# First attention stage of a decoder layer: transfers held in order, key and value weights by chunk halves, and a new order of projections around the scores

## The chip, the cores and the metric

The program runs on all 8 cores of one Trainium2 chip, one batch element on each core, with no exchange between the cores. Each core has TensorE (PE, matmuls and transposes), VectorE (DVE), ScalarE (ACT), GpSimd (POOL), SyncE (SP, which issues nearly all transfers) and 16 DMA engines. The metric is the device time in microseconds of the slowest core.

## What is computed

x is (8, 128, 512), so one core has 128 tokens of 512 features. Three sublayers follow each other, each added to its input and normalized:

```python
# 1. self attention: 32 query heads of 16, 8 key/value heads, rope, causal mask
q, k, v = x @ Wq, x @ Wk, x @ Wv             # 512x512, 512x128, 512x128
q, k = rope(q), rope(k)
a = softmax(mask(q @ k.T / sqrt(16))) @ v
x = layernorm(x + a @ Wo)                    # Wo 512x512
# 2. cross attention: keys and values from [context, x]; 32 heads of 128, 4 kv heads
h = concat(ctx, x)                           # 128 + 128 rows
q, k, v = x @ Wq2, h @ Wk2, h @ Wv2          # 512x4096, 512x512, 512x512
x = layernorm(x + softmax(q @ k.T / sqrt(128)) @ v @ Wo2)   # Wo2 4096x512
# 3. mixture of LoRA experts, the best 2 of 8
x = layernorm(x + x @ base.T + bias + 2 * sum_e w_e * (x @ A_e.T) @ B_e.T)
```

## The kernel before

All orders are written out by hand: each engine has one instruction stream, and streams meet at semaphores alone. The change lies in the first stage (self attention, the first 33 us) and in four matmuls at the very end.

**Transfers.** SP issues everything in one go without a wait, in this order (L284 to L308): xt (x transposed, 256 KB), the first part of Wq (wq_in[0], columns 0 to 255, chunks 0 and 1 of four chunks of 128 rows), the small rope table, the second part (wq_in[1], same columns, chunks 2 and 3), Wk (the first 128 columns of wkv, L292), the other two parts of Wq (columns 256 to 511), Wv (L293), the context cx_raw, and then the stream of 1 MB weight blocks of stage 2: block 0 (cross keys, in two halves), block 1 (cross values) with wo (Wo of stage 1) behind it, block 2 and on. From the fifth block, SP waits until POOL has split the block that held the buffer.

**Self attention on PE** (L647 to L683) runs: six matmuls that nobody reads (warm_up), the mask of waves 0 to 2 (masked), q's first half (project_q(0), two pairs of chunks with add_x between), k (project_k, L415), the transposes of q's first half, the first two chunks of q's second half (project_q(1, (0, 1))), the mask of wave 3, the transposes of k's first half (transpose_k(0)), the scores of waves 0 to 3 (L466), transpose_k(1), the other two chunks of q's second half, v (project_v, L422), then transposes of probabilities alternating with the scores of waves 4 to 7. There are 8 waves of four heads. A wave's path is: scores on PE, negated_maximum on DVE, exponentials on ACT, transpose_probs on PE, probs_copy on ACT or DVE, weigh_values on PE. Four banks hold scores, so the mask of wave 4 waits for the exponentials of wave 0, and so on.

**DVE** (L1121 on): rope_q(0) when q's first half is ready, rope_k (all of k, five operations), maxima of waves 0 and 1, rope_q(1), maximum 2, the scaled copy of q's second half (queries_scaled(1)), maximum 3, probs_copy(1).

**ACT** (L880 on): the scaled copy of q's first half, two copies of transposed k (keys_in_blocks), exponentials(0), the copy of v (values_in_blocks), exponentials(1), probs_copy(0), exponentials(2) and (3).

**POOL** waits for cx_raw, splits the context and blocks 0 and 1 by itself, and then subtracts for every later piece of 128x512 (L351), once ACT has made the high part.

**The end** (L744 to L751): the LoRA term goes into both halves of the last product, then std_copied and bias_set are waited for, then the bias term goes into both halves; ff_ready counts the halves for bn_stats on DVE (L1028).

## Time and profile before

| | us |
|---|---|
| median of 3 runs | 140.32 (139.2 to 140.97) |
| the profiled execution, its own time | 139.99 |
| its span on the slowest core (core 1) | 138.2 |
| spans of the other cores | 136.0 to 138.0 |
| PE busy, POOL busy, ACT busy | 128.0, 106.2, 93.7 |
| chain that ended last | PE 84%, DMA 6%, DVE 4%, ACT 2% |

The span is from a core's first to its last instruction; the 1.8 us between span and time lie around it. The chain that ended last is followed back from the last instruction to whatever released each step; its shares say which engine the time hangs on.

### The profile page before, as it was taken

How to read it: one execution, taken by the hardware profiler on the slowest of the kernel's cores; microseconds unless marked ns; L12 is line 12 of the kernel's file. 1: busy time of each engine (PE TensorE's matmuls, PEld its weight loads, DVE VectorE, ACT ScalarE, POOL GpSimd, SP SyncE). 2: the span in 40 equal slices, each digit the busy share in tenths (PEclk: the TensorE clock that was granted, in tenths of full speed). 3: DMA queues.
4: the chain of work that ended last, by engine and by line, in shares of the span. 5: the costliest groups of instructions: out<-in, count | busy, mean ns of one | idle time of the engine just before them, and what ended most of it. 6: DMA issues, size and time to landing. Idle time of an engine off the chain costs nothing.

```text
span 138.2 us, 2495 instructions; the slowest of 8 cores (136.0 to 138.2 us)
## 1 busy us (share of the span) xinstructions
PE 128.0 (93%) x846; PEld 103.9 (75%) x846; DVE 85.9 (62%) x203; ACT 93.7 (68%) x229; POOL 106.2 (77%) x109
## 2 busy tenths in 40 slices
PE   7848989999999999999999999999999999999940
PEld 1436846675888888898898899888999888865820
DVE  0024678855622447968767867788887987437752
ACT  4002498785788799999789787999986444235251
POOL 7001999989998699999999999999999999700000
PEclk9999999999999999999999999999999999999998
DMA  4799999977282573574583484376365000000002
GB/s 118 133 257 373 299 320 346 322 266 206 114 287 92 228 285 90 237 273 130 209 294 142 171 304 171 140 299 228 121 265 164 0 0 0 0 0 5 0 0 76
DMA packets 5538, 24.06 MB, mean 174 GB/s; under 512 B 659, under 2 KB 1939, under 8 KB 3094
## 3 DMA queue, kind: packets, MB, share of 16 engines
q1 hardware_dynamic: 5382, 23.77, 50.5%
q8 instruction: 7, 0.11, 0.4%
q10 hardware_dynamic: 144, 0.13, 0.3%
q14 instruction: 5, 0.04, 0.1%
HBM read 23.64 MB, written 0.26 MB: 173 GB/s over the span
## 4 chain that ended last, share of the span: by engine, by line
PE 84%; DMA 6%; DVE 4%; ACT 2%; SPq 1%; issue 1%; DVEq 0%
PE bank L386 57%; PE bank L377 12%; DMA wkv<-in_wkv 6%; PE bank L486 3%; PE bank L739 3%; PE bank L466 2%; PE bank L513 2%; PE bank L410 1%; DVE stats L1028 1%; PE bank L732 1%; PE bank L418 1%; PE bank L455 1%; DVE share_of L1019 1%; PE bank L427 1%; PE bank L745 1%
## 5 line engine op out<-in xcount | busy, mean ns | idle before, releaser
L351 POOL TENSOR_TENSOR wl<-raw,wh 128x512 fp32r<-128x512 f32 x72 | 90.3, 1296 | 2.9 <-ACT wh L758 2.2
L758 ACT ACTIVATE wh<-raw 128x512 fp32r<-128x512 f32 x64 | 35.5, 632 | 0.5 <-PE bank L386 0.5
L758 ACT ACTIVATE xpth<-bank 128x512 fp32r<-128x512 f32 x16 | 9.6, 600 | 13.2 <-PE bank L377 13.2
L386 PE MATMUL bank<-wh,xtl 128*128 128x512 f32 x40 | 17.0, 426 | 0.0
L386 PE MATMUL bank<-wh,xth 128*128 128x512 f32 x40 | 15.8, 394 | 0.0
L386 PE MATMUL bank<-wl,xth 128*128 128x512 f32 x40 | 15.7, 393 | 0.0
L1103 DVE TENSOR_SCALAR xp<-bank,xsum 128x256 f32<-128x256 f32 x32 | 14.0, 480 | 0.6
L851 ACT ACTIVATE bank<-bank,xmax 128x256 f32<-128x256 f32 x32 | 14.3, 450 | 0.0
L965 DVE TENSOR_TENSOR xptl<-bank,xpth 128x512 fp32r<-128x512 f32 x16 | 11.0, 688 | 4.5 <-ACT xpth L758 4.4
L1094 DVE TENSOR_REDUCE xmax<-bank 128x2 f32<-128x512 f32 x16 | 11.0, 686 | 3.7 <-PE bank L386 3.7
L386 PE MATMUL bank<-wl,xoh 128*128 128x512 f32 x32 | 13.0, 408 | 0.0
L386 PE MATMUL bank<-wh,xoh 128*128 128x512 f32 x32 | 12.5, 391 | 0.0
L1115 DVE CAST xoh<-bank 128x256 fp32r<-128x256 f32 x16 | 6.8, 423 | 6.7 <-PE bank L386 6.5
L386 PE MATMUL bank<-wh,xol 128*128 128x512 f32 x32 | 10.5, 390 | 0.0
L377 PE MATMUL bank<-ident,xp 128*128 128x128 f32 x64 | 9.6, 273 | 0.0
L386 PE MATMUL bank<-kh,xql 128*128 128x256 f32 x32 | 9.5, 297 | 0.0
L792 ACT ACTIVATE probs<-bank,smax 128x128 f32<-128x128 f32 x32 | 9.1, 388 | 0.1
L386 PE MATMUL bank<-kh,xqh 128*128 128x256 f32 x32 | 9.1, 284 | 0.0
L386 PE MATMUL bank<-kl,xqh 128*128 128x256 f32 x32 | 9.0, 283 | 0.0
L386 PEld LDWEIGHTS bank<-wh,xth 128*128 128x128 f32 x40 | 7.5, 188 | 1.8
L386 PEld LDWEIGHTS bank<-wl,xth 128*128 128x128 f32 x40 | 7.6, 189 | 1.1
L386 PE MATMUL bank<-xpth,vh 128*128 128x256 f32 x32 | 8.4, 283 | 0.0
(154 smaller groups left out, 277.1 us busy)
## 6 DMA issues: line engine op xcount, KB each, us to landing
raw<-in_stream SPq DMA_DIRECT2D x18, 1024.0 KB, 5.7
wq<-in_wq SPq DMA_DIRECT2D x4, 256.0 KB, 6.9
raw<-in_stream SPq DMA_DIRECT2D x2, 512.0 KB, 9.9
wo<-in_wo SPq DMA_DIRECT2D x1, 1024.0 KB, 16.3
raw<-in_lora SPq DMA_DIRECT2D x1, 528.0 KB, 3.4
wkv<-in_wkv SPq DMA_DIRECT2D x2, 256.0 KB, 8.1
xt<-in_xt SPq DMA_DIRECT2D x1, 256.0 KB, 3.0
cx_raw<-in_context SPq DMA_DIRECT2D x1, 256.0 KB, 8.3
```

What stands on the lines that cost most here:

```text
L351: pool.tensor_tensor(piece(wl, n, j), piece(raw, n, j), piece(wh, n, j).bitcast(F32), ALU.subtract).then_inc(w_split, 1)
L377: last = pe.transpose(dst[:, j * P:(j + 1) * P], s, ident[:])
L386: mm = pe.matmul(o, l, r, start=(first and i == 0), stop=(last and i == len(ops) - 1), skip_group_check=True)
L486: mm = pe.matmul(o[quad * QUAD:(quad + 1) * QUAD, 0:T], stationary(w, (1 - e) * HD), pt[:, w % 4, i, :], start=(e == 0), stop=(e == 1), sk ...
L739: pe.matmul(FFB[a][:, 0:D // 2], x2t[:, c, :], base_rows(c)[:, HALVES[a]], start=(c == 0), stop=False, skip_group_check=True)
L758: return act.activation(o, i, ACT.Copy, scale=scale)
L792: last = act.activation(probs[:, g % 2, i, :], SC[g % len(SC)][:, i * T:(i + 1) * T], ACT.Exp, bias=smax[:, g % len(SC), i:i + 1])
L851: last = act.activation(s, s, ACT.Exp, bias=xmax[:, u % 2, j:j + 1], accum_out=xsum[:, u % 2, 0, j:j + 1])
L965: return dve.tensor_tensor(o, whole, high.bitcast(F32), ALU.subtract)
L1094: dve.tensor_reduce(xmax[:, u % 2, :], XS[u % 2][:, :].rearrange("p (j k) -> p j k", j=2), AX_X, ALU.max, negate=True).then_inc(xmax_set, 1)
L1103: last = dve.tensor_scalar(xp[:, u % 2, j, :], XS[u % 2][:, j * KEYS:(j + 1) * KEYS], xsum[:, u % 2, 1, j:j + 1], None, ALU.mult)
L1115: dve.tensor_copy(xoh[:, u % OUT_SLOTS], XO[:, 0:2 * T]).then_inc(xo_hi, 1)
```

## The change

- SP issues xt, the first part of Wq, the table, the second part of Wq, and the first half of wkv (chunks 0 and 1, keys and values together, 256 KB). Then it waits for a transfer to land before each further issue: wq_in[0] before the second half of wkv, wq_in[1] before the third part of Wq, wkv_in[0] before the fourth, wkv_in[1] before cx_raw and all that follows.
- wo is issued between the two halves of block 1, and POOL waits for the first half of block 1 by a semaphore of its own.
- project_k is split at the chunk halves; rope_k is done by halves of the heads, with transpose_k(half) waiting for its half alone. The banks of transposed k swap.
- On PE, q's second half (all four chunks) stands behind transpose_k(1). project_v waits for one copy of transposed k instead of two; transpose_probs(0) waits for the second. masked((4, 5)) moves ahead of transpose_probs(1), transpose_q(1) behind it. Two more unread matmuls stand ahead of q's first half.
- On DVE, maximum 2 moves ahead of rope_q(1), maximum 3 ahead of queries_scaled(1).
- At the end, each half gets its LoRA and bias term before the other half starts.

```diff
--- before.py
+++ after.py
@@ -122,8 +122,8 @@
         wkv = sbuf("wkv", [P, C, 2 * KD], F32, sa)
         wo = sbuf("wo", [P, C, D], F32, sa)
         xt = sbuf("xt", [P, C, T], F32, sa)
-        rot1 = sbuf("rot1", [P, 3, H // 2, HD], F32, sa)
-        rot2 = sbuf("rot2", [P, 3, H // 2, HD], F32, sa)
+        rot1 = sbuf("rot1", [P, 4, H // 2, HD], F32, sa)
+        rot2 = sbuf("rot2", [P, 4, H // 2, HD], F32, sa)
         qrot = sbuf("qrot", [P, 2, D // 2], F32, sa)
         kpad = sbuf("kpad", [P, 2, 2, NS // 2, 2, HD], F32, sa)
         qt = sbuf("qt", [P, C, T], F32, sa)
@@ -175,10 +175,10 @@
         made, consts_in, wo_in, cx_in = (
             sem(n) for n in ("made", "consts_in", "wo_in", "cx_in"))
-        wk_in, wv_in = sem("wk_in"), sem("wv_in")
+        wkv_in = [sem(f"wkv_in{half}") for half in range(2)]
         wq_in = [sem(f"wq_in{part}") for part in range(4)]
         raw_in = [sem(f"raw_in{s}") for s in range(RAWS)]
-        first_keys_in = sem("first_keys_in")
+        first_keys_in, first_values_in = sem("first_keys_in"), sem("first_values_in")
         bias_in, stored = sem("bias_in"), sem("stored")
         w_hi, w_hi_pool, w_split = sem("w_hi"), sem("w_hi_pool"), sem("w_split")
         xt_landed, k_ready, v_ready, q_ready = (sem(n) for n in ("xt_landed", "k_ready", "v_ready", "q_ready"))
@@ -209,7 +209,7 @@
         block = ctx.enter_context(nc.Block())
-        QB, KEYB, VALB, QTB, KTB = bank[0:2], bank[6], bank[0], (bank[5], bank[1]), (bank[6], bank[0])
+        QB, KEYB, VALB, QTB, KTB = bank[0:2], bank[6], bank[0], (bank[5], bank[1]), (bank[0], bank[6])
         SC, WO_ACC = bank[2:6], bank[7]
         KB, VB, KXB, X1B = (bank[4], bank[0]), bank[1], bank[2], (bank[3], bank[5])
         XS, XPT, XO, XQT, XQ, XY = bank[0:2], bank[2:4], bank[4], bank[5], bank[6], bank[7]
@@ -281,16 +281,27 @@
         @block.sync
         def _(sp):
+            def query_weights(a, half):
+                chunks = slice(half * C // 2, (half + 1) * C // 2)
+                sp.dma_start(wq[:, a, chunks, :], sa_wq[a, :, chunks, :]).then_inc(wq_in[2 * a + half], 16)
+            def key_value_weights(half):
+                chunks = slice(half * C // 2, (half + 1) * C // 2)
+                sp.dma_start(wkv[:, chunks, :], sa_wkv[:, chunks, :]).then_inc(wkv_in[half], 16)
             sp.dma_start(xt[:], xt_in).then_inc(xt_landed, 16)
-            for a in range(2):
-                for half in range(2):
-                    chunks = slice(half * C // 2, (half + 1) * C // 2)
-                    sp.dma_start(wq[:, a, chunks, :], sa_wq[a, :, chunks, :]).then_inc(wq_in[2 * a + half], 16)
-                    if (a, half) == (0, 0):
-                        sp.dma_start(consts[:], table).then_inc(consts_in, 16)
-                if a == 0:
-                    sp.dma_start(wkv[:, :, 0:KD], sa_wkv[:, :, 0:KD]).then_inc(wk_in, 16)
-            sp.dma_start(wkv[:, :, KD:2 * KD], sa_wkv[:, :, KD:2 * KD]).then_inc(wv_in, 16)
+            query_weights(0, 0)
+            sp.dma_start(consts[:], table).then_inc(consts_in, 16)
+            query_weights(0, 1)
+            key_value_weights(0)
+            sp.wait_ge(wq_in[0], 16)
+            key_value_weights(1)
+            sp.wait_ge(wq_in[1], 16)
+            query_weights(1, 0)
+            sp.wait_ge(wkv_in[0], 16)
+            query_weights(1, 1)
+            sp.wait_ge(wkv_in[1], 16)
             sp.dma_start(cx_raw[:], context).then_inc(cx_in, 16)
             for n in range(NW):
                 if n >= RAWS:
@@ -302,10 +313,13 @@
                     sp.dma_start(raw[n][:, 0:C // 2, :], stream[n][:, 0:C // 2, :]).then_inc(first_keys_in, 16)
                     sp.dma_start(raw[n][:, C // 2:, :], stream[n][:, C // 2:, :]).then_inc(raw_in[n], 16)
+                elif n == XV:
+                    sp.dma_start(raw[n][:, 0:C // 2, :], stream[n][:, 0:C // 2, :]).then_inc(first_values_in, 16)
+                    sp.dma_start(wo[:], sa_wo).then_inc(wo_in, 16)
+                    sp.dma_start(raw[n][:, C // 2:, :], stream[n][:, C // 2:, :]).then_inc(raw_in[n], 16)
                 else:
                     sp.dma_start(raw[n % RAWS][:], stream[n]).then_inc(raw_in[n % RAWS], 16)
-                if n == XV:
-                    sp.dma_start(wo[:], sa_wo).then_inc(wo_in, 16)
                 if n == BASE:
                     sp.wait_ge(proj_ready, 1)
@@ -342,8 +356,8 @@
             pool.tensor_tensor(cxl[:], cx_raw[:], cxh[:].bitcast(F32), ALU.subtract).then_inc(cx_split, 1)
             for n, j in PIECES:
                 if (n, j) in POOL_PIECES:
-                    if n == XK and j < C // 2:
-                        pool.wait_ge(first_keys_in, 16)
+                    if j < C // 2:
+                        pool.wait_ge(first_keys_in if n == XK else first_values_in, 16)
                     else:
                         pool.wait_ge(raw_in[n], 16)
                     pool.tensor_copy(piece(wh, n, j), piece(raw, n, j)).then_inc(w_hi_pool, 1)
@@ -412,17 +426,17 @@
                     if c == C - 1:
                         mm.then_inc(q_ready, 1)
-            def project_k():
-                pe.wait_ge(wk_in, 16)
-                for c in range(C):
+            def project_k(half):
+                pe.wait_ge(wkv_in[half], 16)
+                for c in range(half * C // 2, (half + 1) * C // 2):
                     mm = pe.matmul(KEYB[:, 0:KD], xt[:, c, :], wkv[:, c, 0:KD], start=(c == 0), stop=(c == C - 1),
                                    skip_group_check=True)
-                mm.then_inc(k_ready, 1)
+                if half == 1:
+                    mm.then_inc(k_ready, 1)
             def project_v():
-                pe.wait_ge(wv_in, 16)
-                pe.wait_ge(kt_copied, 2)
+                pe.wait_ge(kt_copied, 1)
                 for c in range(C):
                     mm = pe.matmul(VALB[:, 0:KD], xt[:, c, :], wkv[:, c, KD:2 * KD], start=(c == 0), stop=(c == C - 1),
                                    skip_group_check=True)
@@ -435,7 +449,7 @@
                               skip_group_check=True)
             def transpose_k(half):
-                pe.wait_ge(roped_k, 1)
+                pe.wait_ge(roped_k, half + 1)
                 transpose_blocks(KTB[half], [kpad[:, half, e].rearrange("p r e d -> p (r e d)") for e in range(2)])\
                     .then_inc(kt_ready, 1)
@@ -470,8 +484,10 @@
             def transpose_probs(w):
                 pe.wait_ge(exp_done, w + 1)
-                if w == 1:
+                if w == 0:
+                    pe.wait_ge(kt_copied, 2)
+                elif w == 1:
                     pe.wait_ge(v_copied, 1)
                 elif w >= 2:
                     pe.wait_ge(*PT_COPIED(w - 2))
@@ -647,23 +663,25 @@
             warm_up(WARM_START)
             pe.wait_ge(made, 5)
             masked(range(NS // 2 - 1))
+            warm_up(2, QB[1])
             project_q(0, (0, 1))
             add_x((0, 1))
             project_q(0, (2, 3))
             add_x((2, 3))
-            project_k()
+            project_k(0)
+            project_k(1)
             transpose_q(0)
-            project_q(1, (0, 1))
             masked((NS // 2 - 1,))
             transpose_k(0)
             scores(0, range(NS // 2))
             transpose_k(1)
+            project_q(1, (0, 1))
             project_q(1, (2, 3))
             project_v()
             transpose_probs(0)
+            masked((4, 5))
+            transpose_probs(1)
             transpose_q(1)
-            transpose_probs(1)
-            masked((4, 5))
             scores(1, (0, 1))
             transpose_probs(2)
             weigh_values(0)
@@ -744,9 +762,9 @@
             for a in range(2):
                 pe.matmul(FFB[a][:, 0:D // 2], lw[:], lora_rows()[:, HALVES[a]], start=False, stop=False,
                           skip_group_check=True)
-            pe.wait_ge(std_copied, 1)
-            pe.wait_ge(bias_set, 6)
-            for a in range(2):
+                if a == 0:
+                    pe.wait_ge(std_copied, 1)
+                    pe.wait_ge(bias_set, 6)
                 pe.matmul(FFB[a][:, 0:D // 2], std_rows[:], bias_rows[:, HALVES[a]], start=False, stop=True,
                           skip_group_check=True).then_inc(ff_ready, 1)
@@ -976,11 +994,11 @@
                 link(dve.tensor_tensor(r2[:, :, HALF:], v[:, :, 0:HALF], sin, ALU.mult))
                 return r1, r2
-            def rope_k():
-                r1, r2 = (r.rearrange("p (h r) d -> p h r d", h=2) for r in rotate(KEYB[:, 0:KD], KV, 2))
+            def rope_k(half):
+                r1, r2 = rotate(KEYB[:, half * KD // 2:(half + 1) * KD // 2], KV // 2, 2 + half)
                 for e in range(2):
-                    last = dve.tensor_tensor(kpad[:, :, e, :, e, :], r1, r2, ALU.add)
+                    last = dve.tensor_tensor(kpad[:, half, e, :, e, :], r1, r2, ALU.add)
                 last.then_inc(roped_k, 1)
             def rope_q(half):
@@ -1122,13 +1140,14 @@
             dve.wait_ge(consts_in, 16)
             rope_q(0)
             dve.wait_ge(k_ready, 1)
-            rope_k()
+            rope_k(0)
+            rope_k(1)
             negated_maximum(0)
             negated_maximum(1)
+            negated_maximum(2)
             rope_q(1)
-            negated_maximum(2)
+            negated_maximum(3)
             queries_scaled(1)
-            negated_maximum(3)
             probs_copy(1)
             negated_maximum(4)
             negated_maximum(5)
```

## Rows read from the trace of the kernel before

**Rows 1.** Spans and granted clock of all cores

```profile
core 0: 136.5 us, clock 0.998
core 1: 138.2 us, clock 0.997
```

**Rows 2.** Chain of waits, core 1: start us, us, what

```profile
2.58 7.86 DMA wkv<-in_wkv
...
10.49 1.16 PE bank L418 x8
...
11.87 0.87 PE bank L410 x4
...
13.30 0.39 ACT kt L758
...
13.74 1.15 PE bank L466 x16
14.88 0.37 PE bank L377 x2
15.25 0.87 PE bank L410 x4
16.12 0.91 PE bank L427 x8
...
17.04 0.28 ACT vpad L758
...
18.41 0.65 PE bank L377 x4
19.06 0.43 PE bank L455 x2
19.50 1.06 PE bank L466 x8
```

**Rows 3.** Timeline of DVE, core 1: start, us, operation, idle before it

```profile
10.31 0.43 DVE L991 TENSOR_TENSOR qrot<-rot 128x256 f32<-128x256 f32 x1
11.69 0.29 DVE L974 TENSOR_TENSOR rot<-bank,consts 128x128 f32<-128x128 f32 x1 [0.95 <-PE bank L418]
11.89 0.22 DVE L975 TENSOR_TENSOR rot<-bank,consts 128x64 f32<-128x64 f32 x1
...
12.28 0.49 DVE L983 TENSOR_TENSOR kpad<-rot 128x128 f32<-128x128 f32 x2
```

**Rows 4.** Timeline of PE, core 1, q's first half, chunks 2 and 3

```profile
8.18 1.13 PE L410 MATMUL bank<-wq,xt 128*128 128x256 f32 x4 [1.82 <-DMA wq<-in_wq]
```

**Rows 5.** Timeline of SP, core 1: the issues behind that of Wk

```profile
3.25 1.07 SPq L288 DMA_DIRECT2D wq<-in_wq  x2
```

**Rows 6.** Transfers, core 1, issued at 0.7 and at 3.25; last column: us to landing

```profile
xt<-in_xt SPq DMA_DIRECT2D x1, 256.0 KB, 3.0
...
wq<-in_wq SPq DMA_DIRECT2D x1, 256.0 KB, 7.9
```

**Rows 7.** Transfers, core 0, issued at 2.6: Wk

```profile
wkv<-in_wkv SPq DMA_DIRECT2D x1, 256.0 KB, 4.8
```

**Rows 8.** Busy time in a stretch, core 0: last columns DMA share, GB/s

```profile
4.00:6.00 2.00, 2.00 (x7) 1.38 (x5) 0.00 (x0) 0.00 (x0) 0.00 (x0) 1.00 0.88 215
```

**Rows 9.** The same stretch on core 1

```profile
4.00:6.00 2.00, 1.87 (x10) 1.11 (x8) 0.00 (x0) 0.00 (x0) 0.00 (x0) 1.00 0.50 61
```

**Rows 10.** Timeline of POOL, core 1: the first operation on the context

```profile
13.35 0.61 POOL L340 CAST cxh<-cx_raw 128x512 fp32r<-128x512 f32 x1 [10.07 <-DMA cx_raw<-in_context]
```

**Rows 11.** Page, costliest groups: busy us, mean ns, idle before, its releaser

```profile
L351 POOL TENSOR_TENSOR wl<-raw,wh 128x512 fp32r<-128x512 f32 x72 | 90.3, 1296 | 2.9 <-ACT wh L758 2.2
```

**Rows 12.** Timeline of all engines, core 1, the bias term and what follows

```profile
132.41 0.50 PE L750 MATMUL bank<-bias_rows,std_rows 3*128 3x256 f32 x2
132.82 0.76 DVE L1028 BATCH_NORM_STATS2 stats<-bank 128x6 f32<-128x256 f32 x2 [2.07 <-PE bank L750]
```

**Rows 13.** Timeline of PE, core 7, q's first half, chunks 0 and 1

```profile
5.30 2.05 PE L410 MATMUL bank<-wq,xt 128*128 128x256 f32 x4 [0.41 <-DMA wq<-in_wq]
```

## The prediction, made before the changed kernel ran

> **What bounds the kernel now.** I read the spans of the cores first. Core 1 is the slowest with 138.2 us and core 0 ends 1.7 us ahead of it [rows 1]. The metric is the slowest core, so what counts is what the change does to cores like core 1. The chain of waits on core 1 comes next [rows 2]: it starts with the landing of Wk at 2.58 + 7.86 = 10.44, goes through k's projection, the first scores at 13.74, the rest of q's second half (15.25), v (16.12), the copy of v (17.04), the exponentials of wave 1, their transposes (18.41), the mask (19.06) and the scores of waves 4 and 5 at 19.50. Behind that point the changed kernel has the order of before, and 84% of the chain is PE, so I carry a shift of those scores to the end one to one. I call the start of these second scores S1 (19.50), the start of the first scores S0 (13.74), and the start of the rope of k on DVE R (11.69 [rows 3]).
>
> PE is the bound from S0 on; ahead of it DMA is. What the change can win therefore lies in R, and what it can lose lies between R and the end.
>
> **R to S0: a gain of 0.28.** Today R to S0 takes 13.74 - 11.69 = 2.05. The rope of k is five operations, two of them the pair that ends at 12.28 + 0.49 = 12.77 [rows 3]. By halves, every operation has half the width. From the rows, 128 columns cost 0.29 and 64 cost 0.22, so a halving saves about 0.07 on a wide operation; I take 0.07 for the first, 0.035 for each of the two narrow ones and 0.07 for each of the pair: 0.28. The second half follows at once and is ready 1.6 us after R; its transposes are wanted at S0 + 1.15, that is R + 2.9, so it hides behind the first scores. R to S0 becomes 1.77. With k's transposes in different banks nothing else in this stretch changes. The first two chunks of q's second half (0.87 at 11.87 [rows 2]) leave it; they cost nothing there today, since PE would wait for the rope of k.
>
> **S0 to S1: a loss of 1.50.** Today it takes 19.50 - 13.74 = 5.76. Now, step by step [rows 2]: scores 1.15, transposes of k's second half 0.37, q's second half 2 x 0.87 = 1.74, v 0.91: v is ready at S0 + 4.17 where it was ready at S0 + 3.30. ACT stands in values_in_blocks meanwhile, and behind it in ACT's queue are the exponentials of wave 1, so the 0.87 is not absorbed. From v ready (17.03) to the transposes of wave 1 (18.41) it is 1.38 today, the copy of v and four exponentials; that stays. Then comes what the new order makes: the mask of wave 5 must wait for these exponentials and stands ahead of the transposes (half of the 0.43 at 19.06: 0.22; the mask of wave 4 fits into PE's wait), the transposes 0.65, the transposes of q's second half 0.37, and now the scaled copy of them on DVE with PE idle, 0.39 as the like copy of k on ACT at 13.30 with 0.04 of handing over on either side: 0.47. Sum: 4.17 + 1.38 + 0.22 + 0.65 + 0.37 + 0.47 = 7.26. Today the transposes and that copy lie under the wait for the exponentials. The loss is 7.26 - 5.76 = 1.50. Maximum 2 ahead of rope_q(1) costs nothing: q's second half is ready at S0 + 3.3, its rope lasts 1.3, and its transposes are wanted only at S0 + 6.4.
>
> So S1 = R + 1.77 + 7.26 = R + 9.03. To stay at 19.50, R has to be 10.47, that is 1.22 us earlier than today. This is the question of the case.
>
> **R itself.** R waits for two things.
> - The rope of q's first half, which ends at 10.31 + 0.43 = 10.74 [rows 3]. It hangs on the second part of Wq, for which PE waited until 8.18 [rows 4]: q's rope ends 2.6 us after that landing.
> - k_ready. Today all four chunks (1.16) run behind the landing L of Wk. Now the first two run when the first half of wkv lands, and 0.58 + 0.04 run behind L, the landing of the second half.
>
> Up to 4.7 us the queue holds the same transfers of the same sizes as before, only Wk's are replaced by half of wkv. So I leave the landing of the second part of Wq where it is, and the first bound gives R = 10.75. For L the rows give both ends. The transfer that stood third behind xt's pair and now has its place taken by wkv's second half is the third part of Wq, issued at 3.25 [rows 5] and landed 7.9 later [rows 6], at 11.15: then R = 11.77. At the other end stands core 0, whose Wk landed at 2.58 + 4.8 = 7.4 [rows 7]: then L doesn't count and R is 10.75. The hold keeps later transfers off the engines while wkv is on its way, which speaks for the early side; I take L = 10.1 to 10.3 on the worst of the slow cores, R = 10.9 and S1 = 19.93, 0.43 later than today.
>
> Why some cores are late at all shows in the stretch from 4 to 6 us: core 1 moves 61 GB/s with its engines busy half the time [rows 9], core 0 moves 215 [rows 8]. The Trainium skill (HBM Reference, Specifications) says that the two cores of a pair share the bandwidth of their memory and gives some 358 GB/s to each when both stream; the trace agrees that a pair divides something, though far below that share and unevenly. By that figure the 1.33 MB through wkv would take 3.7 us on each core and L would not count; by the rows it may.
>
> **The hold: cover for the rest.** Transfers that now wait: the fourth part of Wq is issued when the first half of wkv lands (at most 10.4). A transfer of 256 KB on an empty queue takes 3.0 [rows 6], so it lands by 13.4; it is wanted behind transpose_k(1) and two chunks, at S0 + 2.4 = 15. cx_raw is issued at L instead of at 4.95; it lands at 13.1 to 14.2, where POOL started at 13.35 [rows 10]. POOL may thus start 0.9 us late. Its queue holds the split of the whole stream, but it waits 2.2 us later on for ACT's high parts [rows 11], which takes this up. wo moves ahead of half a block, to an earlier landing; the chain shows no wait for it. All of this I cost at nothing. The two unread matmuls cost 0.43 at full rate (the mask's pair at 19.06 [rows 2]) and twice that at half; the wait of 1.82 [rows 4] covers them on core 1. On core 0, which has less wait, they and the 1.22 above come to some 2 us, which brings it from 136.5 to about core 1's level and not above it.
>
> **The end: a gain of 0.3.** bn_stats of both halves start at 132.82, behind the bias pair (0.50 at 132.41) [rows 12]. With one half finished ahead of the other's LoRA term, the first of the two bn_stats (half of 0.76) runs beside it: 0.38 at most, nothing if std_copied comes late. I take 0.3.
>
> **Sum.** Against the profiled execution: +0.43 - 0.3 = +0.1 on core 1; four cores can be the slowest, and the worst landing of them decides, for which I add 0.2. 139.99 + 0.3 = 140.3; the median of the runs stands 0.33 above the profiled time, so 140.6.
>
> **The rivals.**
> - A, the hold gives the starved cores what their partners take today. For it: the 61 against 215 GB/s. [...] Price: at most core 1 reaches core 0's start, 1.7 earlier in everything ahead of R except what the order costs: R = 9.8 to 10.1, S1 = 18.8 to 19.1, -0.4 to -0.7, with the end -0.7 to -1.0: 139.3 to 139.6.
> - B, the second half of wkv is late on a slow core (L = 11.15): S1 = 20.8, +1.3 - 0.3: 141.3. For it: the place in the queue. Against it: the rings are no longer filled behind it.
> - C, the one that ends on the slower side: PE's clock. PE has less to do between R and S0 than today. On core 7, q's first four matmuls took 2.05 us behind a wait [rows 13], on core 1 1.13 [rows 4]: a core can run this stage at the lower of the two levels, 1.2 GHz. If that happens from S0 on, the 4.17 us of PE work take 1.8 times as long, +3.3, which makes 143.6. It decides if the clock is down at S0 and stays down until v. The Trainium skill (TensorE: Matmul & The Clock Gate, HAM oscillation) tells of PE waiting for transfers and starting each piece of work at half rate; here the wait of 1.82 on core 1 was followed by a full-rate 1.13, so the trace does not agree for waits of this length.
> - D, the hold starves POOL or ACT: cx_raw or block 0 later than 16 us. It would have to eat the 2.2 of POOL's waits and more: +1 to +3, 142 or so.
>
> **How the numbers follow.** Forecast as above (139.7 to 141.0) 0.50; A 0.22; B 0.16; C 0.05; D 0.04; something faster than A 0.03. Two per cent are 2.8 us, about what a measurement of this kernel can tell from no change. Only C and half of D pass it on the slow side, with the top of B and the spread of the runs: 0.08. Faster by 2.8 us has almost no source: 0.03. Within 2%: 0.89. The range runs from A's lower end with a little room, 139.1, to between B and D, 142.0.
>
> **What would show it.** In the changed profile: R at 10.7 to 11.1 on the slow cores, with q's rope as its releaser; R to S0 about 1.8; v ready 4.2 behind S0; a gap of 0.5 on PE between the transposes of q's second half and the scores of waves 4 and 5; S0 to S1 7.3; bn_stats apart at the end; POOL's start between 12.5 and 14.3 and PE nowhere waiting for POOL behind it. Wrong it is if the second part of Wq lands well ahead of 8.1 on the slow cores (A), or if PE's matmuls behind S0 take twice their time (C).

## The result, and the profile of the changed kernel

| | us |
|---|---|
| changed kernel, median of 4 runs | 141.48 (140.98 to 141.81) |
| kernel before, beside it, median of 4 runs | 139.76 |
| ratio, with its 95% interval | 1.0126 [1.0083, 1.0169] |
| predicted | 140.6 (139.1 to 142.0) |
| profiled execution of the changed kernel | 141.53, slowest span 139.7 |

Here and below a median is over all runs of a kernel and a ratio over its undisturbed ones, so the two can differ a little; where they do, the ratio counts.

The changed kernel is 1.7 us slower, where +0.3 was forecast. The time lies in the range, but by a sum in which one gain came out larger than forecast, two gains did not come at all, and a loss that stood among the rivals came at another place.

Spans and granted clocks of the cores, after:

```profile
core 2: 138.3 us, clock 0.993
...
core 4: 139.6 us, clock 0.975
...
core 7: 139.7 us, clock 0.975
```

Six cores lie between 137.8 and 138.3, where before they ran from 136.0 to 138.2 [rows 1]: the cores have become equal. Two stand out, 1.3 us behind the rest, and both have a clock of 0.975. They set the time of this execution.

The page's shares of the chain that ended last, by engine:

```profile
PE 90%; DVE 5%; ACT 2%; issue 1%; DVEq 0%
```

DMA, 6% of the chain before, is gone from it: PE on this core waits for no transfer. The timeline of DVE on core 7, the slowest:

```profile
9.59 0.43 DVE L1009 TENSOR_TENSOR qrot<-rot 128x256 f32<-128x256 f32 x1
9.97 0.22 DVE L992 TENSOR_TENSOR rot<-bank,consts 128x64 f32<-128x64 f32 x1
```

R, the start of k's rope, is 9.97, where core 1 had 11.69 [rows 3]. Over the eight cores it is 9.4 to 10.1. It is q's rope that releases it, as forecast, but 0.9 us earlier than forecast: PE starts on q's second pair of chunks at 7.56, where core 1 had to wait for the second part of Wq until 8.18. The timeline of PE on the same core, from there to the second scores:

```profile
10.98 0.39 PE L469 MATMUL bank<-maskb,identb 128*128 128x512 bf16 x1 [0.48 <-ACT qt L776]
11.21 0.38 PE L391 MATMUL bank<-ident,kpad 128*128 128x128 f32 x2
12.07 1.15 PE L480 MATMUL bank<-kt,qt 32*128 32x256 f32 x16 [0.47 <-ACT kt L776]
...
17.60 0.39 PE L469 MATMUL bank<-maskb,identb 128*128 128x512 bf16 x1 [0.75 <-ACT probs L810]
...
18.27 0.38 PE L391 MATMUL bank<-ident,qrot 128*128 128x128 f32 x2
19.26 1.16 PE L480 MATMUL bank<-kt,qt 32*128 32x256 f32 x8 [0.61 <-DVE qt L1015]
```

- R to S0 is 12.07 - 9.97 = 2.10, not 1.77. The half rope of k is done at 10.78, but PE takes its transposes only at 11.21: ahead of them stands the mask of wave 3, which waits for ACT's scaled copy of q.
- S0 to S1 is 19.26 - 12.07 = 7.19, where 7.26 was summed up. The two new waits are there: 0.75 ahead of the mask of wave 5, 0.61 ahead of the scores.
- S1 is thus 19.26. Core 1 before has 19.50 in its chain [rows 2], but the chain counts a matmul from the end of the one ahead of it. The timeline, as used for 19.26, says 19.43:

```profile
19.43 1.13 PE L466 MATMUL bank<-kt,qt 32*128 32x256 f32 x8
```

On the same view, then, S1 is 0.17 earlier, and S0 to S1 took 5.69 before. Up to here the slowest core has lost nothing.

What comes behind S1 is in the chains of waits. Core 7, after:

```profile
19.26 1.16 PE bank L480 x8
20.41 1.05 PE bank L391 x4
21.46 1.86 PE bank L502 x32
...
24.52 1.06 PE bank L480 x8
...
34.63 3.44 PE bank L400 x15
```

Core 2, after:

```profile
19.33 1.13 PE bank L480 x8
20.47 0.59 PE bank L391 x4
21.05 1.01 PE bank L502 x32
...
23.08 1.06 PE bank L480 x8
...
33.19 3.43 PE bank L400 x15
```

Both reach S1 at the same time, and then the same four transposes take 1.05 against 0.59, the same 32 matmuls 1.86 against 1.01. Stage 2 (L400) starts 1.44 us later on core 7. The busy time in stretches of 4 us (PE first, then the other engines; clock, DMA share, GB/s) shows why. Core 7, after:

```profile
16.00:20.00 4.00, 2.64 (x21) 2.02 (x21) 2.21 (x5) 3.76 (x14) 3.43 (x4) 1.00 1.01 298
20.00:24.00 4.00, 4.00 (x45) 2.84 (x42) 1.82 (x3) 1.74 (x6) 3.84 (x5) 0.57 1.03 426
```

Core 2, after:

```profile
16.00:20.00 4.00, 2.64 (x21) 2.03 (x21) 3.28 (x6) 3.68 (x14) 3.84 (x5) 1.00 1.01 185
20.00:24.00 4.00, 4.00 (x55) 2.56 (x52) 3.05 (x5) 2.96 (x10) 3.76 (x6) 1.00 0.97 323
```

Core 1, before:

```profile
16.00:20.00 4.00, 3.50 (x27) 2.54 (x27) 3.71 (x9) 3.72 (x15) 3.84 (x5) 1.00 1.03 351
```

The order now leaves PE idle for 1.36 us of the 4 ahead of 20, where it was 0.50. On cores 4 and 7 the granted clock then falls to 0.57 over the next 4 us, that is, mostly the lower of its levels (1.2 GHz); on the other six, with the same 2.6 us of work, it stays. At the end, core 2 after, all engines:

```profile
131.38 0.60 PE L763 MATMUL bank<-raw,lw 128*128 128x256 f32 x2
...
131.91 0.38 PE L768 MATMUL bank<-bias_rows,std_rows 3*128 3x256 f32 x1
...
132.22 0.70 PE L763 MATMUL bank<-raw,lw 128*128 128x256 f32 x2
132.32 0.43 DVE L1046 BATCH_NORM_STATS2 stats<-bank 128x6 f32<-128x256 f32 x1 [1.63 <-PE bank L768]
...
132.85 0.38 PE L768 MATMUL bank<-bias_rows,std_rows 3*128 3x256 f32 x1
...
133.73 0.21 DVE L1048 BATCH_NORM_AGGREGATE meanvar<-stats 128x2 f32<-128x12 f32 x1
```

And core 1 before, the part of it that [rows 12] left out:

```profile
131.45 1.03 PE L745 MATMUL bank<-raw,lw 128*128 128x256 f32 x4
...
133.62 0.21 DVE L1030 BATCH_NORM_AGGREGATE meanvar<-stats 128x2 f32<-128x12 f32 x1
```

The first of the two bn_stats does run beside PE's second half. But PE itself now ends later: from the first LoRA product to the end of the last bias matmul it is 133.23 - 131.38 = 1.85, where it was 132.91 - 131.45 = 1.46. To the aggregate it is 2.35 against 2.17: 0.18 lost, not 0.3 won. Core 7 has the same 2.35.

The 1.5 us between the slowest spans, 139.7 and 138.2, are then accounted for: S1 0.17 earlier; from S1 to stage 2 15.37 us (34.63 - 19.26) where core 1 before had 13.85 (33.28 - 19.43), +1.52; the end +0.18. Core 2 after, whose clock stays, takes 13.86 from S1 to stage 2.

### The profile page after: what moved, and what is told of

It reads as the page before. It is cut to its first block, busy times and chain, and to the rows that moved or that the text cites. A ratio compares the mean times of both kernels' runs of the same rounds, so it can differ in the third digit from the quotient of the medians.

```text
span 139.7 us, 2505 instructions; the slowest of 8 cores (137.8 to 139.7 us)
## 1 busy us (share of the span) xinstructions
PE 131.0 (94%) x848; PEld 105.5 (75%) x848; DVE 86.3 (62%) x208; ACT 93.8 (67%) x229; POOL 106.1 (76%) x109
## 4 chain that ended last, share of the span: by engine, by line
PE 90%; DVE 5%; ACT 2%; issue 1%; DVEq 0%
PE bank L400 56%; PE bank L391 12%; PE bank L502 3%; PE bank L424 3%; PE bank L415 3%; PE bank L757 2%; PE bank L480 2%; PE bank L529 2%; PE bank L469 2%; PE bank L750 1%; DVE stats L1046 1%; PE bank L763 1%; DVE share_of L1037 1%; PE bank L441 1%; PE bank L735 1%
## 5 line engine op out<-in xcount | busy, mean ns | idle before, releaser
L400 PE MATMUL bank<-wh,xtl 128*128 128x512 f32 x40 | 17.0, 426 | 0.0
L400 PE MATMUL bank<-wh,xth 128*128 128x512 f32 x40 | 15.8, 394 | 0.0
L400 PE MATMUL bank<-wl,xth 128*128 128x512 f32 x40 | 15.7, 393 | 0.0
L869 ACT ACTIVATE bank<-bank,xmax 128x256 f32<-128x256 f32 x32 | 14.3, 449 | 0.0
L400 PE MATMUL bank<-wl,xoh 128*128 128x512 f32 x32 | 13.0, 408 | 0.0
L400 PE MATMUL bank<-wh,xoh 128*128 128x512 f32 x32 | 12.5, 391 | 0.0
L400 PE MATMUL bank<-wh,xol 128*128 128x512 f32 x32 | 10.5, 390 | 0.0
L400 PE MATMUL bank<-kh,xql 128*128 128x256 f32 x32 | 9.5, 297 | 0.0
L400 PE MATMUL bank<-kh,xqh 128*128 128x256 f32 x32 | 9.1, 284 | 0.0
L400 PE MATMUL bank<-kl,xqh 128*128 128x256 f32 x32 | 9.0, 283 | 0.0
L400 PEld LDWEIGHTS bank<-wh,xth 128*128 128x128 f32 x40 | 7.5, 188 | 1.8
L400 PEld LDWEIGHTS bank<-wl,xth 128*128 128x128 f32 x40 | 7.6, 189 | 1.1
L400 PE MATMUL bank<-xpth,vh 128*128 128x256 f32 x32 | 8.4, 283 | 0.0
```

The source lines that it names most:

```text
L400: mm = pe.matmul(o, l, r, start=(first and i == 0), stop=(last and i == len(ops) - 1), skip_group_check=True)
L869: last = act.activation(s, s, ACT.Exp, bias=xmax[:, u % 2, j:j + 1], accum_out=xsum[:, u % 2, 0, j:j + 1])
```

## Theories

- **T1, the clock.** The new order idles PE at 16 to 20 us, on some cores the clock falls behind it, and that is what makes the changed kernel slower. Filling PE's waits must give the time back, although nothing gets shorter by it.
- **T2, the order.** The 7.19 from S0 to S1 alone makes it slower; the hold only pays for a part. The old order with the new transfers must then be faster than before.
- **T3, the transfers.** The waits of SP do nothing for the starved cores; the better starts are luck of these runs.

## Experiments: what each part costs

**The hold.** Without SP's four waits:

```diff
-            sp.wait_ge(wq_in[0], 16)
             key_value_weights(1)
-            sp.wait_ge(wq_in[1], 16)
             query_weights(1, 0)
-            sp.wait_ge(wkv_in[0], 16)
             query_weights(1, 1)
-            sp.wait_ge(wkv_in[1], 16)
             sp.dma_start(cx_raw[:], context).then_inc(cx_in, 16)
```

> The changed kernel without the four waits of SP in the first stage; sizes and order of the transfers stay. Theory (the hold is what brought q's and k's weights early to all eight cores): at least one core gets the second part of Wq or wkv late again, the rope of k starts at 10.7 or later there instead of at 9.7 to 10.1, and the time rises from 141.5 to 142.2 or more. Rival (rows of 1 KB and 2 KB instead of 512 B did it, the waits do nothing): the rope of k starts by 10.1 on every core and the time stays within 0.3 of 141.5.

Measured: 142.36, ratio 1.0178 [1.0096, 1.0259]. S0 lies at 11.56 to 12.77 over the cores (with the hold 11.53 to 12.14, before 11.46 to 13.74), S1 at up to 19.96. How the second part of Wq fares, whose queue ahead of it is the same in all three kernels, shows in the time from its issue (at 2.1) to its landing:

| us, cores 0 to 7 | |
|---|---|
| before | 4.0, 6.0, 4.2, 5.9, 5.4, 4.2, 4.0, 6.0 |
| changed, without the waits | 4.6, 5.7, 6.0, 4.0, 4.7, 5.8, 4.8, 5.0 |
| changed | 4.2, 4.7, 5.3, 3.7, 3.9, 5.2, 5.2, 3.6 |

Before, each pair of neighbours (0 and 1, 2 and 3, and so on) has an early and a late core. With the hold the latest comes 0.7 sooner and the early ones lose nothing; without it the latest is where it was, though sizes and order are the new ones. The other traces of this study agree: in the nine kernels with a hold no core takes more than 5.6, in the five without it the latest takes 5.7 to 7.5. So T3 loses. The latest S0 is about 1.0 earlier than before even without the waits; the new place of k's weights and the halved rope are both in that, and these traces do not separate them. In time the difference to the changed kernel (142.36 against 141.48) lies within the two intervals: it is not shown by this pair.

**The order alone.** The new orders of PE and DVE, with their banks and waits, in the kernel before; transfers and end as before:

```diff
@@ PE @@
             transpose_q(0)
-            project_q(1, (0, 1))
             masked((NS // 2 - 1,))
             transpose_k(0)
             scores(0, range(NS // 2))
             transpose_k(1)
+            project_q(1, (0, 1))
             project_q(1, (2, 3))
             project_v()
             transpose_probs(0)
-            transpose_q(1)
-            transpose_probs(1)
             masked((4, 5))
+            transpose_probs(1)
+            transpose_q(1)
             scores(1, (0, 1))
@@ DVE @@
-            rope_q(1)
             negated_maximum(2)
-            queries_scaled(1)
+            rope_q(1)
             negated_maximum(3)
+            queries_scaled(1)
```

> The kernel before with the new orders of PE and DVE alone (and the swapped banks that they need). By the sum of the prediction the step from the first scores to the second takes 7.2 instead of 5.8 on every core: 141.1 to 141.4. If the idle stretches that this makes on PE also bring the clock down on some core, as in the changed kernel, that core adds 1.3 to 1.6 more: 142.3 to 143.

Measured: 141.58, ratio 1.011 [1.0043, 1.0177]. S0 to S1 is 7.19 on the cores at full rate (core 0: 11.70 to 18.89). Core 6 shows what the prediction had called rival C, in the stretch where it was put. PE's timeline on core 6:

```profile
12.78 2.09 PE L466 MATMUL bank<-kt,qt 32*128 32x256 f32 x16 [0.47 <-ACT kt L760]
...
15.28 3.35 PE L410 MATMUL bank<-wq,xt 128*128 128x256 f32 x8
18.46 1.05 PE L427 MATMUL bank<-wkv,xt 128*128 128x128 f32 x8
...
22.57 1.13 PE L466 MATMUL bank<-kt,qt 32*128 32x256 f32 x8 [0.61 <-DVE qt L999]
```

Its busy time by stretch:

```profile
8.00:12.00 4.00, 2.15 (x13) 1.52 (x13) 1.84 (x8) 0.38 (x1) 0.00 (x0) 0.92 1.00 269
12.00:16.00 4.00, 3.53 (x22) 2.33 (x21) 1.12 (x2) 0.86 (x3) 2.85 (x4) 0.50 0.97 334
```

After a stretch in which PE worked 2.15 of 4 us, the sixteen scores take 2.09 instead of 1.15 and the eight matmuls of q 3.35 instead of 1.89; S0 to S1 becomes 22.57 - 12.78 = 9.79, and that run took 143.17. The price set for C (+3.3) was 0.7 too high, since v (L427) ran at full rate again. Over the kernel's runs both cases of the expectation occur: 141.08 and 141.14 at clocks of 0.987, 142.01 and 143.17 at 0.976 and 0.975. The first two are still 1.0 above the kernel before beside them (140.05), so the order costs time without such a fall too.

**The old order, with all the rest of the change:**

```diff
@@ PE, against the changed kernel @@
             transpose_q(0)
+            project_q(1, (0, 1))
             masked((NS // 2 - 1,))
             transpose_k(0)
             scores(0, range(NS // 2))
             transpose_k(1)
-            project_q(1, (0, 1))
             project_q(1, (2, 3))
             project_v()
             transpose_probs(0)
-            masked((4, 5))
-            transpose_probs(1)
             transpose_q(1)
+            transpose_probs(1)
+            masked((4, 5))
             scores(1, (0, 1))
```

DVE's order is set back with it (not shown here).

> The changed kernel with the orders of PE and DVE in the first stage set back; transfers, hold, k by halves and the new end stay. Theory (the transfers win, the order loses): second scores start 5.8 us behind the first ones instead of 7.2, at about 17.8 on every core, no core's clock falls behind them, spans 136.3 to 137.0, time 138.3 to 138.7, that is 1% below the kernel before. Rival (the third part of Wq is now too late for its old place): PE waits up to 1 us ahead of it and the time is 139.2 or more.

Measured: 140.03, ratio 1.0013 [0.9979, 1.0046]: no faster than before, and 1.3 us above the 138.3 to 138.7 of T2. S0 to S1 is back at 5.69. But the third part of Wq is wanted ahead of the scores again, and the hold issues it late. PE's timeline on core 1, where k's rope starts at 9.63:

```profile
11.01 1.13 PE L424 MATMUL bank<-wq,xt 128*128 128x256 f32 x4 [0.83 <-DMA wq<-in_wq]
...
13.05 1.15 PE L480 MATMUL bank<-kt,qt 32*128 32x256 f32 x16 [0.47 <-ACT kt L776]
```

S0 comes 3.4 us behind R there instead of 2.1, and 2.2 to 2.9 behind it on the other cores. Half of T2 stands: against the changed kernel's 1.0126 [1.0083, 1.0169] the intervals do not meet, so with these transfers the new order costs about 1%. The other half falls, that the old order would then be faster than before: the hold delays q's second half, and the new order is what hides that.

**PE's waits filled.** Nothing is shortened; two unread matmuls stand in each of the two new waits, tied to semaphores that are to make them run inside it:

```diff
             transpose_probs(0)
-            masked((4, 5))
+            masked((4,))
+            pe.wait_ge(roped_q, 2)
+            warm_up(2, bank[1])
+            masked((5,))
             transpose_probs(1)
             transpose_q(1)
+            pe.wait_ge(pt_copied, 1)
+            warm_up(2, bank[6])
             scores(1, (0, 1))
```

> The changed kernel with two unread matmuls in each of the two waits of PE between v and the second scores (into banks that are free there); they fit into the waits, so the order costs what it did. Theory (PE's idleness between 16 and 20 us brings the clock down on one or two cores, and these set the time): granted clock 0.985 or more on every core, no stretch at half rate behind 20 us, slowest span about 138.5, time 140.1 to 140.4. Rival (the clock falls for another reason, or the fall is not what sets the time): a core at 0.975 stays and the time is 141.5.

Measured: 140.45, ratio 1.0034 [0.9997, 1.007], against 1.0126 [1.0083, 1.0169] for the changed kernel: the intervals do not meet. The lowest clock of a core is 0.986 or more in each of its 10 runs. The stretch on core 7, as above:

```profile
16.00:20.00 4.00, 3.69 (x23) 1.96 (x22) 1.86 (x5) 3.54 (x13) 3.44 (x4) 1.00 1.06 294
20.00:24.00 4.00, 4.00 (x54) 2.67 (x52) 3.43 (x6) 2.78 (x9) 3.84 (x5) 1.00 0.99 362
```

S0 to S1 is 7.19 there (11.51 to 18.70), as without them. It is the same on three more cores; on the other four the unread matmuls start late, behind DVE's rope of q, and it is 7.31 to 7.75. In spite of that T1 is borne out: work that nobody reads brings back 1 us or so.

The traces of all kernels say how sure a fall is. On 36 cores PE works 2.6 of the 4 us from 16 to 20, and on five of them the clock falls to 0.57 in the next 4 (two of the changed kernel, two without the hold, one with k's transposes ahead of the mask, below). On the other 76, where it works longer, it never falls there. So this fall came only behind the idle time, and only on some of the cores that had it.

Nor is the fall the whole of the time. Of the changed kernel's four runs two have a core at 0.975 (141.53 and 141.43). The other two have none under 0.983, and took 141.81 and 140.98; their slowest cores (140.0 at 0.983, 139.1 at 0.996) were late without it, and no trace says from what.

**The end alone:**

```diff
-            pe.wait_ge(std_copied, 1)
-            pe.wait_ge(bias_set, 6)
-            for a in range(2):
+                if a == 0:
+                    pe.wait_ge(std_copied, 1)
+                    pe.wait_ge(bias_set, 6)
                 pe.matmul(FFB[a][:, 0:D // 2], std_rows[:], bias_rows[:, HALVES[a]], start=False, stop=True,
```

> The kernel before with the new order of the last four products alone. From the changed kernel's rows: the three-row bias product between two LoRA products costs PE more than the overlap of the two bn_stats gains. From the start of the first LoRA product to the start of the mean and variance on DVE 2.15 to 2.2 us instead of the 2.01 before. The prediction had 1.7. The time itself is too coarse for it.

Measured: 142.45 in its single run, which says nothing of the end, since core 7 got its weights late in it (its first stage, not touched here, made its span 140.7). The reading is the stretch on core 0:

```profile
130.00 0.60 PE L745 MATMUL bank<-raw,lw 128*128 128x256 f32 x2
...
132.35 0.21 DVE L1030 BATCH_NORM_AGGREGATE meanvar<-stats 128x2 f32<-128x12 f32 x1
```

Again 2.35, where core 0 before has 131.89 - 129.72 = 2.17. (The expectation counts in the chain of waits, which starts the first product 0.17 later: there it is 2.18 against 2.01, as expected.) The split costs PE 0.39: the four LoRA products took 0.96 in a row and take 0.53 + 0.63 in two pairs, and the two bias products 0.50 together and 0.31 + 0.38 apart. DVE gains 0.21 of it back. Which part of the alternation costs it, the three rows, the other stationary weights or the bank, was not tested.

**k's transposes ahead of the mask of wave 3:**

```diff
             transpose_q(0)
-            masked((NS // 2 - 1,))
             transpose_k(0)
+            masked((NS // 2 - 1,))
             scores(0, range(NS // 2))
```

> The changed kernel with the transposes of k's first half ahead of the mask of wave 3. Theory (the halved rope of k is ready 0.2 us before that mask may start, since the mask waits for the scaled copy of q; so halving k brought nothing): from the start of k's rope to the first scores 1.75 instead of 2.10, everything behind 0.35 earlier, the time 141.1 to 141.3 if the clock falls as before on one core. Rival (ACT's copy of q, ahead of that of k in ACT's queue, sets it): 2.0 or more and no difference.

PE's timeline on core 0, where R is 9.87:

```profile
10.74 0.44 PE L391 MATMUL bank<-ident,kpad 128*128 128x128 f32 x2 [0.33 <-DVE kpad L1001]
...
11.65 0.50 PE L480 MATMUL bank<-kt,qt 32*128 32x256 f32 x4 [0.26 <-ACT kt L776]
```

R to S0 is 1.78, against 2.10 and against the 1.77 of the prediction. The halved rope does bring what was worked out, once the mask does not stand in front of it. (Without the hold, five cores have 1.77 or 1.78 with the mask in front: k's weights come later there, and the mask is done by then.) In time: 141.01, ratio 1.0045 [0.9999, 1.0091], whose interval overlaps that of the changed kernel. In 6 of its 10 runs a core's clock is 0.976 or lower, in the profiled one core 3, again behind 2.64 of 4 us at 16 to 20. The four runs without such a core took 140.56 to 141.55, hardly less.

**q's transposes into the first wait:**

```diff
             transpose_probs(0)
-            masked((4, 5))
-            transpose_probs(1)
+            masked((4,))
             transpose_q(1)
+            masked((5,))
+            transpose_probs(1)
             scores(1, (0, 1))
```

> The changed kernel with the transposes of q's second half moved between the masks of waves 4 and 5, into the wait for the exponentials of wave 1. Theory (in the changed order these transposes and the scaled copy behind them lie open): first to second scores 6.2 us instead of 7.2, PE's wait for the copy on DVE gone; with about 1 us less idleness on PE between 16 and 20 us no core falls to the lower clock. Slowest span 137.4 or so, time 139.2 to 139.8 instead of 141.5. Rival (the copy still comes late, since DVE or the waves set the pace): first to second scores stay above 6.8 and the time above 140.8.

Measured: median 141.24, ratio 1.0047 [1.0, 1.0095]. S0 to S1 is 17.73 - 11.44 = 6.29 on core 2, PE works 3.52 of 4 us at 16 to 20, and seven of the profile's cores have spans of 136.6 to 137.6, 1 us less than the changed kernel's. PE's timeline there:

```profile
16.06 0.43 PE L391 MATMUL bank<-ident,qrot 128*128 128x128 f32 x2
...
17.73 1.13 PE L480 MATMUL bank<-kt,qt 32*128 32x256 f32 x8
```

The time follows in part. Two of the eleven runs took 156, with two cores at 0.83; the median of the other nine is 140.56 and the best are 139.78 to 139.94, where 139.2 to 139.8 was expected. The interval overlaps that of the changed kernel. In the profiled run core 3 took 139.5, since its first part of Wq came late, a wait ahead of the part that is changed:

```profile
4.82 1.01 PE L415 MATMUL bank<-const-bfloat16-1.0 128*1 128x512 bf16 x2
6.63 2.04 PE L424 MATMUL bank<-wq,xt 128*128 128x256 f32 x4 [0.80 <-DMA wq<-in_wq]
```

Behind the wait stand four matmuls at half rate, as on core 7 before [rows 13]. This is not a fall: the two unread matmuls ahead of the wait were at half rate already (1.01, where two of the same take 0.59 on core 7 of the kernel with filled waits). The wait came while PE had not reached the full rate. The recorded clock is 1.00 all through this stretch, so at the start of the kernel the rate has to be read from the durations. Five of the fourteen traces have such a core, two of them with the hold, which does nothing for the transfers that stand ahead of it.

**Without the two extra unread matmuls** (the line that is left out is warm_up(2, QB[1]), ahead of q's first half):

> The changed kernel without the two unread matmuls ahead of q's first half. They end at 5.76 on most cores, so they hold q's first matmul back by up to 0.9 us where its weights landed before 5. Theory A (they only cost): k's rope starts 0.2 to 0.7 earlier on most cores, spans and time 0.2 to 0.6 lower, 140.9 to 141.3. Theory B (they bring the higher clock early, as is their use): without them some cores run q's first half and x's part at half rate up to 7 or 9 us, as core 7 did in the kernel before, the rope of k starts up to 0.7 later there, and the time is the same or up to 0.5 higher.

Measured: 141.49, ratio 1.0122 [1.0039, 1.0205], not to be told from the time with them. The profile shows both sides: core 0 starts q at 4.79, and core 5 runs the same matmuls at half rate (2.04 behind a wait of 0.59, then 1.52) and ends at 139.3. To cost them at nothing was right within what these four runs can tell, though for more reasons than the one given.

## Experiments: a better arrangement

From these readings I put together: the third part of Wq released with the second half of wkv, one of q's chunks of the second half on either side of k's transposes, the mask behind k's transposes, q's transposes in the first wait, and DVE's order and the end of before.

```diff
@@ SP, against the changed kernel @@
             key_value_weights(1)
-            sp.wait_ge(wq_in[1], 16)
             query_weights(1, 0)
-            sp.wait_ge(wkv_in[0], 16)
+            sp.wait_ge(wq_in[1], 16)
             query_weights(1, 1)
@@ PE @@
             transpose_q(0)
-            masked((NS // 2 - 1,))
+            project_q(1, (0,))
             transpose_k(0)
+            masked((NS // 2 - 1,))
+            project_q(1, (1,))
             scores(0, range(NS // 2))
             transpose_k(1)
-            project_q(1, (0, 1))
             project_q(1, (2, 3))
             project_v()
             transpose_probs(0)
-            masked((4, 5))
-            transpose_probs(1)
             transpose_q(1)
+            masked((4,))
+            transpose_probs(1)
+            masked((5,))
             scores(1, (0, 1))
```

> What the runs so far point to: transfers as in the changed kernel, but the third part of Wq released together with the second half of wkv (when the first part of Wq has landed); on PE one chunk of q's second half on either side of the transposes of k's first half and its mask, the rest, v and the transposes of q as in the kernel before, the mask of wave 4 ahead of the transposes of wave 1; DVE order and end as before. Theory: k's rope starts at 9.3 to 10 on every core, second scores at 17.2 to 17.6 on every core, no clock fall, spans 136.0 to 136.8, time 138.0 to 138.7. Rival (the earlier release gives the hold's gain back, or the third part of Wq still comes late): some core starts its second scores behind 18.3, and the time is 139.4 or more.

S1 came to 17.15 to 18.30 on all cores, about a microsecond or more ahead of the changed kernel. The time followed in half of the ten runs, which took 139.19 to 140.85; the other half took 141.48 to 142.5. So the median is 141.17, and the ratio, 0.9994 [0.9941, 1.0047], is that of the first half. PE's timeline on core 1, profiled in a run of the second half (141.48), tells where it went:

```profile
26.47 1.53 PE L528 MATMUL bank<-wo,attn_t 128*128 128x512 f32 x2 [1.79 <-DMA wo<-in_wo]
```

The hold issues wo at 11.3, it lands 15.0 later, and a first stage that is over sooner waits for it: 1.79 us here, 1.07 to 1.56 on three more cores. On core 1 the clock fell behind that wait as well (0.62 from 26 to 30). So wo is issued ahead of block 1's first half:

```diff
@@ SP @@
+                    sp.dma_start(wo[:], sa_wo).then_inc(wo_in, 16)
                     sp.dma_start(raw[n][:, 0:C // 2, :], stream[n][:, 0:C // 2, :]).then_inc(first_values_in, 16)
-                    sp.dma_start(wo[:], sa_wo).then_inc(wo_in, 16)
```

> The kernel called both, with Wo issued ahead of the first half of block 1 instead of between its halves. There, four of eight cores waited 1.1 to 1.8 us for Wo at its first use (24.6 us), and one of them then ran at the lower clock; the four others ended at 136.0 to 136.3. Theory (with the first stage early, Wo is what is late next): 512 KB fewer ahead of it bring it to 24.5 or earlier, at most one core waits and by less than 0.7, no clock fall, slowest span 137.0, time 138.4 to 139.2. Rival (the memory shared by the pair is full by then, so that the order moves nothing, or block 1 now comes late for POOL): waits of 1 us stay and the time is 139.7 or more.

Measured: 138.7 in 12 runs (138.36 to 139.26), ratio 0.9948 [0.9917, 0.9979], where the kernel before had 139.6: faster than both kernels, than the one before by 0.5%. Cores, and PE on core 3:

```profile
core 2: 135.6 us, clock 0.998
...
core 6: 136.8 us, clock 0.998
```

```profile
11.57 1.15 PE L479 MATMUL bank<-kt,qt 32*128 32x256 f32 x16
...
17.05 1.13 PE L479 MATMUL bank<-kt,qt 32*128 32x256 f32 x8
```

All eight spans lie between 135.6 and 136.8; no core waits for wo; PE works 3.75 of 4 us at 16 to 20 on core 3 (3.32 to 3.95 over the cores), and no run has a core's clock under 0.986.

The same move of wo with the plain old order, to see whether wo or the order was worth it:

> The kernel called old_order, with Wo issued ahead of the first half of block 1. There one core of eight waited 0.7 us for Wo. Theory: that wait goes, nothing else changes; what sets the time is the core that gets the third part of Wq last (it waited 1.4 us for it). 139.3 to 139.9, 0.1 to 0.5 below the kernel before. Rival (the waits for Wo made the slow runs): 138.8 or less.

Measured: 139.87, ratio 1.0023 [0.9989, 1.0057], as expected: wo alone is worth nothing that these runs can tell while the third part of Wq sets S0 (core 6 waits for it 1.24 us, to 11.72, and has S0 at 13.76).

And the best arrangement without SP's three waits:

> The best kernel so far (both_wo) without SP's three waits of the first stage, order and sizes of the transfers as they are. Theory (the hold itself is worth about 1 us on the worst core, as between the changed kernel and no_hold): some cores start their second scores behind 18.0 again where both_wo had 16.9 to 17.9; time 139.4 to 140. Rival (with rows of 1 KB and more and Wo ahead the order alone does it): within 0.3 of both_wo, 138.4 to 139.0.

Measured: 140.1, ratio 0.9968 [0.9925, 1.0011]. On core 4 the matmuls for the second part of Wq begin at 9.65 and S1 is 19.61, where with the hold the last core had 17.95. The second part of Wq lands up to 7.5 us behind its issue, against 5.4 at most. That is the hold's effect on the starts, shown twice. Its worth in time stays open: the medians differ by 1.4 us, but the kernel before was as much slower beside this one, and the ratios differ by 0.2% with intervals that overlap.

## Why the prediction was right or wrong, step by step

- **R** (forecast 10.9): 9.97 on the slowest core, 10.1 at most. The step that failed is "I leave the landing of the second part of Wq where it is". The sizes ahead of it in the queue are the same, but what is issued behind it was not without effect: with the hold the latest core has it 5.3 us after its issue, without it 6.0. On core 7 it had landed at 5.7, and R hung on PE itself, which began q at 5.76, behind the unread matmuls. The better landing is rival A, to which I gave 0.22 and whose start (R = 9.8 to 10.1) was met, though the favoured cores gave nothing up for it. L, to which most of the working went, did not matter but for 0.18 on core 6.
- **R to S0** (forecast 1.77): 2.10. The 0.28 of the halved rope were sized rightly (1.78 measured once nothing stands in front), but I followed only DVE. In PE's queue the mask of wave 3 waits for ACT's copy of q and starts at 10.98, about when the full rope would have been done (9.97 + 1.08): the path had a second branch of the same length.
- **S0 to S1** (forecast 7.26, a loss of 1.50): 7.19, a loss of 1.50 against the 5.69 of before in the same view. Each of its terms was in the profile of after, with both waits.
- **Behind S1** (forecast: order of before, carried one to one): +1.52 on core 7 and as much on core 4, nothing on the others. This is the largest miss in the profiled execution. Rival C had the mechanism and, for this kernel, the wrong place: I looked for a fall at S0 and not at the stretch in which my own sum had just put PE idle. The sum contained it: of the 3.2 us from 16.04 to 19.26, 1.36 are the two waits.
- **The end** (forecast -0.3): +0.18. The overlap on DVE came (0.21), but I took the products on PE as the same in either order, and taking LoRA and bias products in turns cost 0.39.
- **The worst core** (+0.2): in the profiled execution the landings no longer decide it; the clock does. In two of the four runs it is neither a fall to 0.975 nor anything that a trace shows.
- **The hold at nothing behind**: held for the changed kernel (POOL began at 11.8 to 14.7, forecast 12.5 to 14.3, and PE waited for it nowhere behind that). "The chain shows no wait for wo" was true of a chain that came late: with S1 1 us earlier, wo was the bound.

In sum, against the forecast of 140.3 for the profiled execution: S1 -0.60 (0.43 later was forecast, 0.17 earlier came), the clock +1.52, the end +0.48, the allowance -0.2, which makes 141.5; 141.53 was measured. The time fell into the range because these cancel in part, not because the likeliest case was the right one.

The rule weighed in the prediction, the Trainium skill (TensorE: Matmul & The Clock Gate, HAM oscillation), tells of PE that waits for data and starts each piece of work at half rate. I let the one wait of 1.82, which full rate had followed, speak against it. The runs agree with it more than I did: the clock fell behind waits for transfers of 2.67 us (the end alone, core 7: 0.50 from 8 to 11 us) and of 1.79 (the first better arrangement, core 1). It also fell behind 0.75 and 0.61 us of waiting for other engines, on two cores of the changed kernel, while six others kept it.

## What to carry to other kernels

When a reordering puts waits on the bounding engine, sum its idle time over the stretch and not only over the path: a wait is paid a second time if the clock falls behind it, and unread work in it can be cheaper than the wait, as it was here. When transfers are held back for the sake of early ones, list what each held transfer is first used for and at what time it must land in the *faster* schedule, since the bound moves to the next of them. And with all cores counted by the slowest, look at how the change moves the spread over the cores before pricing it on one of them.

## What was not expected of the hardware

- The clock fell on two of eight cores with the same busy time ahead of it (2.63 to 2.65 of 4 us on all eight). What picks the cores is not shown.
- What is issued later changed when earlier transfers land. PE began the second pair of q's chunks at 6.16 to 8.18 on the cores before, at 7.03 to 7.64 after, with transfers of the same sizes ahead of it; without the hold 8.16 and, in the last arrangement, 9.65 came back on single cores. The early end of the range rose because PE had more to do ahead, the late end fell with the hold, as the landings themselves did.
- A row of LoRA products broken up by bias products of 3 rows costs PE time: the six products took 1.85 in turns and 1.46 in two unbroken rows. What in the alternation costs it is open.
